# Group-norm statistics of a fused attention and convolution kernel: deviations as matmuls, squares by ScalarE, row sums in two parts

**Trace summary.** The page is one execution under the profiler, slowest core; times in us unless marked ns, Lnnn a source line. Parts: engine busy times, 40 slices in busy tenths (PEclk is TensorE's granted clock), DMA queues, the critical chain, the costliest instruction groups (busy, mean ns, idle before and its releaser), DMA issues.

```text
span 65.8 us, 2300 instructions
## 1 busy us (share of the span) xinstructions
PE 57.7 (88%) x979; PEld 45.9 (70%) x979; DVE 36.9 (56%) x97; ACT 24.5 (37%) x55; POOL 23.9 (36%) x44
## 2 busy tenths in 40 slices
PE   3999999988999999989969769999999999999400
PEld 3999999777794654779959669559795595347100
DVE  1085836699989458405655229904982027969700
ACT  0060129385004640405766628802222962003300
POOL 1078540000000029089783827841865000048000
PEclk9999999999999999999999999999999999999997
DMA  0799999999998002668767666531142302300494
GB/s 0 232 300 224 333 343 375 401 419 419 410 411 336 31 0 65 169 165 179 142 167 168 165 155 159 141 93 40 50 113 68 110 0 60 100 0 10 149 340 150
DMA packets 9330, 11.82 MB, mean 180 GB/s; under 512 B 1560, under 2 KB 7192, under 8 KB 9320
## 3 DMA queue, kind: packets, MB, share of 16 engines
q1 hardware_dynamic: 6392, 8.64, 39.3%
q0 software_dynamic: 1392, 1.92, 12.2%
q10 hardware_dynamic: 1536, 1.11, 5.5%
HBM read 6.94 MB, written 1.05 MB: 121 GB/s over the span
## 4 chain that ended last, share of the span: by engine, by line
PE 72%; DVE 8%; DMA 7%; issue 4%; ACTq 2%; ACT 1%; DVEq 0%
PE bank L764 30%; PE bank L676 16%; DMA cin<-abcA 7%; PE bank L788 4%; PE bank L800 3%; PE bank L734 3%; PE bank L777 3%; PE bank L792 3%; PE bank L772 3%; ACTq L300 2%; PE bank L730 1%; PE bank L738 1%; DVE x L667 1%; ACT abcA L437 1%; PE bank L724 1%
## 5 line engine op out<-in xcount | busy, mean ns | idle before, releaser
L764 PEld LDWEIGHTS bank<-cin,toep 64*64 64x64 f32 x784 | 19.7, 132 | 4.6 <-issue 4.6
L764 PE MATMUL bank<-cin,toep 64*64 64x104 f32 (+3 forms) x784 | 21.2, 259 | 2.0 <-issue 1.5
L676 PE MATMUL bank<-hot 128*128 128x128 f32 x94 | 15.5, 323 | 1.1 <-DVE hot L497 1.1
L279 POOL DMA_DIRECT2D dw<-cout x22 | 13.1, 600 | 6.7 <-ACT cout L465 5.5
L676 PEld LDWEIGHTS bank<-hot 128*128 128x128 f32 x94 | 14.2, 233 | 1.7 <-DVE hot L497 1.1
L621 DVE TENSOR_SCALAR cout<-bank,e_sb 128x128 f32<-128x128 f32 x14 | 4.9, 351 | 15.2 <-PE bank L764 15.1
L465 ACT ACTIVATE cout<-bank,e_sb 128x128 f32<-128x128 f32 x14 | 5.2, 368 | 13.2 <-PE bank L764 13.2
L300 POOL DMA_DIRECT2D cin<-abcA x3 | 2.0, 662 | 15.2 <-ACT abcA L437 15.2
L456 ACT ACTIVATE toep<-tcol,e_sb 128x224 f32<-128x224 f32 x16 | 6.7, 471 | 0.0
L401 POOL TENSOR_TENSOR h2b<-p,dw 64x256 f32<-64x256 f32 x3 | 2.2, 727 | 8.3 <-DMA dw<-cout 8.2
L500 DVE BATCH_NORM_STATS2 st<-x_sb 128x6 f32<-128x256 f32 x8 | 2.9, 417 | 3.2 <-DMA x_sb<-in_x 3.2
(11 more groups left out here) (119 smaller groups left out, 63.7 us busy)
## 6 DMA issues: line engine op xcount, KB each, us to landing
toep<-in_taps SPq DMA_DIRECT2D x10, 448.0 KB, 8.8
dw<-cout POOLq DMA_DIRECT2D x22, 64.0 KB, 3.0
cin<-abcB SPq DMA_DIRECT2D x12, 64.0 KB
out<-x SPq DMA_DIRECT2D x3, 256.0 KB, 2.4
x_sb<-in_x SPq DMA_DIRECT2D x4, 128.0 KB, 3.4
x_sb<-in_x ACTq DMA_DIRECT2D x4, 128.0 KB, 3.6
tcol<-in_narrow SPq DMA_DIRECT2D x1, 448.0 KB, 11.7
e_sb<-in_early SPq DMA_DIRECT2D x1, 404.5 KB, 4.7
```

Source lines behind the costliest of these rows:

```text
L279: eng.dma_start(target(r, i), cout[:, r * T + i, :]).then_inc(done, 16)
L676: mm(to[:, 0:C], hot[:, :], hot[:, :], start=True, stop=True)
L764: ins = mm(dst, toep[part, r, j, kx, :], src, start=(kx == TAP_ORDER[0]), stop=(kx == TAP_ORDER[-1]))
```

**Starting point.**

- measured time: 67.43 us, median of 2 runs (67.29 to 67.58)
- the profiled execution: 67.6 us
- its span in the profile: 65.8 us
- TensorE clock, mean granted: 0.994
- busy: PE / DVE / ACT / POOL: 57.7 / 36.9 / 24.5 / 23.9 us
- chain that ended last: PE / DVE / DMA: 72% / 8% / 7% of the span
- on that chain: line 764 / line 676: 30% / 16%

**Reference program.**

```python
# x: (8, 128, 16, 16)
x = x + L0(gn(x))    # gn: 32 groups of 4 channels, mean and variance over (4, 16, 16) of an image
x = x + L1(gn(x))
# L0: Q, K from the 16 means of 4x4 blocks; A = softmax(Q K^T / sqrt(128)) per image
#     V = x_flat @ Wv.T + bv, summed over each row of 16 pixels; out = A @ Vsum, repeated over the row
# L1: w_in 1x1 (128 -> 256), depthwise 7x7 on 224 channels, then three gated 1x1 products, w_out 1x1
```

**Change tried.**

- The matrix `gavg` gets a companion, `gavg` minus the identity. Two matmuls with them give the deviation of each image half from the group's mean in PSUM, and ScalarE squares it. Before, VectorE subtracted the mean and squared.
- GpSimd sums the first six images' rows before it waits for VectorE's column sums of the last two.
- Fillers go from (3, 6, 3, 2, 5, 7) to (0, 5, 3, 2, 4, 4).
- Small VectorE steps (`mdiff`, `msum`, `m2`, `vbias`, `xrow`) move from after the score maximum to before `k_sb` and the maximum.
- `v2` goes: the two parts of the second variance are added in PSUM by two matmuls. ScalarE makes `o_sb`.
- The first image's sum with its shift, `xo`, is made before `std2` is there, and only scaled after.
- ScalarE issues no DMAs into `cin`. GpSimd issues the second half of rounds 0 to 5, SyncE all else. VectorE evicts two of the four `abcB` banks instead of three, ScalarE the others.

```diff
-WARM = (3, 6, 3, 2, 5, 7)
+WARM = (0, 5, 3, 2, 4, 4)
-ACT_INPUTS = 3
-POOL_INPUTS = range(3, 10)
+POOL_INPUTS = range(6)
-DVE_INB = 3
+DVE_INB = 2
...
 # GpSimd
+            row_sums(0, len(POOL_CHUNKS) * IPC)
             pool.wait_ge(colsum_dve, 1)
+            row_sums(len(POOL_CHUNKS) * IPC, B)
...
 # ScalarE
+            act.wait_ge(dev_ps, 1)
+            nc.scalar.activation(dev2[:, :, :].rearrange("p b s -> p (b s)"), psD[:, 0:2 * B], ACT.Square,
+                                 scale=float(HW // 32)).then_inc(dev2_done, 1)
...
+            act.wait_ge(vbias_done, 1)
+            act.wait_ge(yrow_done, 1)
+            nc.scalar.activation(o_sb[:, :, :].rearrange("p b h -> p (b h)"), psO[:, 0:C], ACT.Identity,
+                                 bias=vbias[:, 0:1], scale=float(W)).then_inc(o_done, 1)
...
-            for r in range(ACT_INPUTS):
-                wait_inA(act)
-                send_in(act, r, 1, cin_in_act[r])
...
 # VectorE
+            nc.vector.tensor_scalar(within2[:, :, :], st[:, :, 2:6:3], 0.5, None, ALU.mult).then_inc(within2_done, 1)
             dve.wait_ge(mean_ps, 1)
-            link(nc.vector.tensor_tensor(dev[:, :, :], st[:, :, 1:6:3],
-                                         psM[:, 0:B].unsqueeze(2).to_broadcast([C, B, 2]), ALU.subtract))
-            nc.vector.scalar_tensor_tensor(dev2[:, :, :], dev[:, :, :], HW / 2.0, dev[:, :, :], ALU.mult, ALU.mult
-                                           ).then_inc(dev2_done, 1)
-            dve.wait_ge(rowsum_pool, 2)
+            dve.wait_ge(rowsum_pool, 4)
...
+            xo_there = mark(nc.vector.tensor_tensor(xo[:, :, :], x_sb[:, 0], ocen[:, 0, :].unsqueeze(2).to_broadcast([C, H, W]),
+                                                    ALU.add))
             dve.wait_ge(std2_done, 1)
             link(nc.vector.reciprocal(a2[:, :], std2[:, :]))
+            dve.wait_ge(dve_step, xo_there)
+            nc.vector.tensor_scalar(x1n[:, 0, :], xo[:, :, :].rearrange("p h w -> p (h w)"), a2[:, 0:1], None, ALU.mult
+                                    ).then_inc(x1n_done, 1)
             link(nc.vector.tensor_tensor(shift[:, :, :], ocen[:, :, :], a2[:, :].unsqueeze(2).to_broadcast([C, B, H]),
                                          ALU.mult))
...
 # TensorE
+            mm(psD[:, 0:2 * B], less_own, st[:, :, 1:6:3], start=True, stop=False)
+            mm(psD[:, 0:2 * B], gavg, st[:, :, 4:0:-3], start=False, stop=True).then_inc(dev_ps, 1)
             mm(psM[:, 0:B], gavg, st[:, :, 1], start=True, stop=False)
...
-            pe.wait_ge(v2_done, 1)
-            mm(psV[:, 0:B], gavg, v2[:, :], start=True, stop=True).then_inc(var2_ps, 1)
+            pe.wait_ge(within_done, 1)
+            mm(psV[:, 0:B], gavg, within[:, :], start=True, stop=False)
+            pe.wait_ge(yq_done, 1)
+            mm(psV[:, 0:B], gavg, yq[:, :], start=False, stop=True).then_inc(var2_ps, 1)
```

More of the change, by code:

```diff
@@ L100, in build @@
         x1n = sb("x1n", [C, B, HW])
-        g_sb = sb("g_sb", [C, C])
+        g_sb = sb("g_sb", [C, 2, C])
         e_sb = sb("e_sb", [C, E_N])
@@ L124, in build @@
         pairs = sb("pairs", [C, len(POOL_CHUNKS) * IPC, HW // 2])
-        dev = sb("dev", [C, B, 2])
         dev2 = sb("dev2", [C, B, 2])
+        within2 = sb("within2", [C, B, 2])
         rowsum2 = sb("rowsum2", [C, B, H // S, 2, S])
@@ L152, in build @@
         within = sb("within", [C, B])
-        vbias = sb("vbias", [C, 2])
+        vbias = sb("vbias", [C, 3])
         xrow = sb("xrow", [C, B, H])
@@ L158, in build @@
         yq = sb("yq", [C, B])
-        v2 = sb("v2", [C, B])
         std2 = sb("std2", [C, B])
@@ L162, in build @@
         shift = sb("shift", [C, B, H])
+        xo = sb("xo", [C, H, W])
         ob = sb("ob", [C, B, H])
@@ L166, in build @@
         bank = [ctx.enter_context(nc.psum_tensor(f"bank{i}", [C, CH], F32)) for i in range(8)]
-        psM, psV = bank[6], bank[7]
+        psM, psV, psD = bank[6], bank[7], bank[4]
         psQ, psK, psVt, psS = bank[0], bank[1], bank[2], bank[3]
@@ L186, in build @@
         pairs_done, colsum_pool, colsum_dve = sem("pairs_done"), sem("colsum_pool"), sem("colsum_dve")
+        dev_ps, within2_done = sem("dev_ps"), sem("within2_done")
         stats_done, mean_ps, dev2_done, var_ps = sem("stats_done"), sem("mean_ps"), sem("dev2_done"), sem("var_ps")
@@ L195, in build @@
         pT_ps, pT_done, o_ps = sem("pT_ps"), sem("pT_done"), sem("o_ps")
-        mean2_ps, v2_done, var2_ps = sem("mean2_ps"), sem("v2_done"), sem("var2_ps")
+        mean2_ps, within_done, yq_done, var2_ps = sem("mean2_ps"), sem("within_done"), sem("yq_done"), sem("var2_ps")
+        xrow_done, yrow_done = sem("xrow_done"), sem("yrow_done")
         vbias_done = sem("vbias_done")
@@ L206, in build @@
         p1_done = sem("p1_done")
-        cin_in_act = [sem(f"cin_in_act{r}") for r in range(ACT_INPUTS)]
         h0_done, pw0_ps, h1_done, pw1_ps, h2a_done = (
@@ L289, in wait_back @@
                     eng.wait_ge(dw_in_act, 16 * PER)
-        def by_act(r, j):
-            return r < ACT_INPUTS and j == 1
         def by_pool(r, j):
@@ L344, in _ @@
                 for j in range(T):
-                    if not by_act(r, j) and not by_pool(r, j):
+                    if not by_pool(r, j):
                         send_in(sp, r, j, cin_in[r * T + j])
@@ L371, in _, with row_sums @@
                                         ALU.add).then_inc(colsum_pool, 1)
+            def row_sums(lo, hi):
+                cs = colsum[:, lo:hi].rearrange("p b (u t s) v -> p (b u) t (s v)", t=2, s=S // 2)
+                rs = rowsum2[:, lo:hi].rearrange("p b u s v -> p (b u) s v")
+                nc.gpsimd.tensor_tensor(rs.rearrange("p n s v -> p n (s v)"), cs[:, :, 0], cs[:, :, 1], ALU.add
+                                        ).then_inc(rowsum_pool, 1)
+                pool.wait_ge(rowsum_pool, 1 if lo == 0 else 3)
+                nc.gpsimd.tensor_tensor(sums[:, 0, lo:hi].rearrange("p b (u v) -> p (b u) v", v=S), rs[:, :, 0], rs[:, :, 1],
+                                        ALU.add).then_inc(rowsum_pool, 1)
             pool.wait_ge(colsum_pool, len(POOL_CHUNKS))
+            row_sums(0, len(POOL_CHUNKS) * IPC)
             pool.wait_ge(colsum_dve, 1)
[L376 to L382, removed]
+            row_sums(len(POOL_CHUNKS) * IPC, B)
             for r in POOL_INPUTS:
@@ L386, in _ @@
                     wait_inA(pool)
-                elif r == ROUNDS_OF[2][0]:
-                    wait_inB(pool)
                 send_in(pool, r, 1, cin_in[r * T + 1])
@@ L407, in _ @@
                 load_image(act, b)
-            act.dma_start(g_sb[:, :], gavg).then_inc(gavg_in, 16)
+            act.dma_start(g_sb[:, :, :], gavg).then_inc(gavg_in, 16)
             act.wait_ge(gavg_in, 16)
-            nc.scalar.activation(warm[:, 0:1], g_sb[:, 0:1], ACT.Sqrt)
+            nc.scalar.activation(warm[:, 0:1], g_sb[:, 0, 0:1], ACT.Sqrt)
+            act.wait_ge(dev_ps, 1)
+            nc.scalar.activation(dev2[:, :, :].rearrange("p b s -> p (b s)"), psD[:, 0:2 * B], ACT.Square,
+                                 scale=float(HW // 32)).then_inc(dev2_done, 1)
             act.wait_ge(early_in, 16)
             act.wait_ge(var_ps, 1)
-            nc.scalar.activation(std[:, :], psV[:, 0:B], ACT.Sqrt, bias=ecol("eps"), scale=2.0 / HW).then_inc(std_done, 1)
-            nc.scalar.activation(warm[:, 1:2], g_sb[:, 0:1], ACT.Exp)
+            nc.scalar.activation(std[:, :], psV[:, 0:B], ACT.Sqrt, bias=ecol("eps"), scale=4.0 / HW).then_inc(std_done, 1)
+            nc.scalar.activation(warm[:, 1:2], g_sb[:, 0, 0:1], ACT.Exp)
             act.wait_ge(qk_ps, 1)
@@ L426, in _ @@
             nc.scalar.activation(vg_sb[:, :], psVG[:, 0:C], ACT.Copy, scale=float(W)).then_inc(vg_done, 1)
-            nc.scalar.activation(warm[:, 2:3], g_sb[:, 0:1], ACT.Sqrt)
+            nc.scalar.activation(warm[:, 2:3], g_sb[:, 0, 0:1], ACT.Sqrt)
+            act.wait_ge(vbias_done, 1)
+            act.wait_ge(yrow_done, 1)
+            nc.scalar.activation(o_sb[:, :, :].rearrange("p b h -> p (b h)"), psO[:, 0:C], ACT.Identity,
+                                 bias=vbias[:, 0:1], scale=float(W)).then_inc(o_done, 1)
             act.wait_ge(var2_ps, 1)
@@ L532, in _ @@
             link(nc.vector.tensor_reduce(sums[:, 1, :, :], colsum[:, :, :, :], AX_X, ALU.add))
+            nc.vector.tensor_tensor(mdiff[:, :], st[:, :, 1], st[:, :, 4], ALU.subtract)
+            nc.vector.tensor_tensor(msum[:, :], st[:, :, 1], st[:, :, 4], ALU.add)
+            nc.vector.tensor_tensor(m2[:, :], st[:, :, 2], st[:, :, 5], ALU.add)
             dve.wait_ge(early_in, 16)
+            for n, times in enumerate((W, W * H, 4 * W)):
+                nc.vector.tensor_scalar(vbias[:, n:n + 1], ecol("bv"), float(times), None, ALU.mult).then_inc(vbias_done, 1)
             dve.wait_ge(qk_ps, 2)
@@ L537, in _ @@
             link(centre(1))
+            dve.wait_ge(vbias_done, 3)
```

(45 more changed lines are left out.)

**Outcome.** Faster: a run takes 3.3% less time than it did.

In the first measurement the changed kernel took 66.63 us in the median of 11 runs (64.94 to 69.17), the kernel before 68.01 us of 10. The ratio, which leaves disturbed executions out on both sides, is 0.967, 95% interval 0.960 to 0.974; on 67.43 us that is 65.2. Measured a second time, beside another 11 runs of the kernel before, the changed kernel took 66.98 us against 67.59 in the median. For this one the ratio is worked out, from the executions nearest to each kernel's fastest: 65.26 and 65.36 against 66.35, 66.61, 66.89 and 67.33, or 65.31 / 66.80 = 0.978. Single executions scatter by more than the change is worth.

A forecast was written before the change was run, and what follows sets the result against it. One dependent chain up to about 28 us, then a convolution that is TensorE's own time and not altered. Terms 0.45 + 0.55 + 0.3 + 0.2 + 0.15 = 1.65 us off 67.43 gave 65.8 us, range 65.2 to 66.6.

The forecast's parts named there:

- First statistics: Ahead of the first Q matmul: variance some 0.3 us earlier by TensorE's deviation and ScalarE's square, four fillers fewer; 0.45 us.
- Softmax: Score maximum to pnorm: most small steps fill VectorE's earlier wait, ScalarE's exponential becomes the limit; 0.55 of 0.73 us.
- Second variance: Ahead of the second standard deviation: step v goes (0.18 us), its matmul takes the other part beforehand; 0.3 us.
- Images: After the second variance: fewer last fillers, image 0 needs only scaling, but image 1 waits for the shift; 0.2 us.
- Inputs: Convolution round 1: no longer held up 0.4 us by a ScalarE-issued input, but SyncE's half must land; 0.15 us.
- The rival: At the square: table loads before and after it, 1.28 us each, in the chain; about 68.3 us, held unlikely.

**Why the prediction was nearly right, and which of its terms were not.**

The forecast was 65.8 us, 1.65 us less than before, faster by over 2%. The first measurement gave a ratio of 0.967, 65.2 us on 67.43; a second one 0.978. The four terms ahead of the convolution were forecast at 1.50 us and made 1.36; 0.03 came between Q and the score maximum.

**The main cause.** The dependent chain from the last image's statistics to the first convolution round became 1.39 us shorter, 20.70 to 19.31 us, and 19.32 in a second trace of the changed kernel. This is what repeats from trace to trace. Of that, the new list of fillers put alone into the kernel before gave 0.41 us, the earlier place of the small VectorE steps alone 0.65, both together 0.97. The other 0.42 came with the rest of the change: the deviations by TensorE, the second variance in two matmuls, the early sum of image 0. None of these was put in alone; set against the trace with the two parts together, 0.08 us of the 0.42 lie ahead of Q, 0.20 between the probabilities and the second standard deviation and 0.19 behind it, less 0.05 ahead of the score maximum.

**First statistics, 0.45 forecast: 0.48 measured, for another reason.** The forecast let TensorE's deviations and ScalarE's square bring the variance forward by 0.3 us, and the fillers follow. The first standard deviation came 0.25 us earlier, and the fillers alone had brought it forward by 0.17: three of them stood in front of the variance's last matmuls. One filler fewer behind these let Q begin 0.28 us after its input was complete instead of 0.50. The first Q matmul came 0.39 us earlier with the fillers alone and 0.48 with everything. The new way of squaring is worth 0.1 us. The row sums in two parts do not show: the centred row sums were complete 2.31 us after the last statistics before, and even the earlier standard deviation was not there until 2.44.

**Softmax, 0.55: 0.54.** Score maximum to normalised probabilities fell from 1.55 to 1.01 us, also with the small VectorE steps moved alone. 0.73 us of small steps left that stretch, and the exponential became its limit, as forecast.

**Second variance, 0.3: 0.09.** This is the term that was mis-sized. From the normalised probabilities to the second standard deviation it took 3.78 us before and 3.69 after. The last steps did give 0.19 us (row values to standard deviation 1.93 to 1.74 us). But the probabilities now came before TensorE had run through V and two fillers, and the transpose stood behind these: probabilities to their transposed copy grew from 0.80 to 0.90 us, in all kernels with the new order. A step that is advanced meets the next engine's program.

**Images, 0.2: 0.25.** The first product with w_in came 0.47 us sooner after the standard deviation (1.50 to 1.03 us), but from there to round 0 it took 8.52 us instead of 8.30, since TensorE then waited for VectorE's images 1 to 3, 1.29 us on the chain. That image 1 would wait was forecast. With the fillers alone, without the early sum, the shorter list of last fillers gained nothing: TensorE stood 0.54 us waiting for image 0.

**Inputs, 0.15: 0.2 us or more at their place, none to be seen in the time.** The forecast was that round 1 would no longer wait for an input that ScalarE issued. That wait, 0.54 to 0.79 us in the five traces with ScalarE issuing, was gone in the three without. In its place stood 0.4 us ahead of round 2 in two of the three, so the first two waits together came to 0.34, 0.36 and nothing. GpSimd's inputs landed in 3.8 us, not in the 3.0 of the trace before. But the eleventh round's interval was 2.36, 1.79 and 0.99 us too long in the three, against 0 to 0.80 in the five; that the way of issuing does this was not shown. With the inputs issued as before the changed kernel took 66.94 us in the median and 65.31 at the lowest, as the changed kernel did (66.98 and 65.26 in its second measurement). The Trainium skill ("Trainium Kernel Development and Optimization", Key Constraints) says that the three issuing queues share the same 16 DMA engines and that issuing from several only saves the issue time; these times agree.

**The rival did not happen.** A table load ahead of the square and one behind it would have cost 2.56 us. The traces of the changed kernel have three loads, as before, and the square of 0.18 us between the first two.

**The step that was too simple.** The prediction took the convolution for TensorE's own time, so that what the chain saves comes off the end. In the traces TensorE's stops in the rounds added up to 2.1 to 4.8 us. From the last statistics to the end of VectorE's last step it took 55.10 us before and 54.99 in the first trace of the changed kernel, whose stops were 1.25 us longer than before, but 52.42 in its second, with stops 1.43 us shorter. These stops and the images explain the scatter between the two traces: 2.68 us fewer stops, less 0.61 us of later images, are 2.07, and the measured times differ by 1.98.

**What stays open.** 1.39 us are 0.979 of 67.43, and the second measurement's 0.978 agrees. The first measurement's interval, 0.960 to 0.974, asks for 1.8 to 2.7. The rest is not the inputs. The changed kernel ran alike in both measurements (lowest 64.94 and 65.26 us), the kernel before did not (67.29 in the first, 66.17 and 66.35 in two later ones), so at least part of the rest lies in how the kernel before ran that time; why it did is not shown. By the medians of all executions the two measurements give 0.980 and 0.991. In the other direction, the small VectorE steps moved alone shortened the chain by 0.65 us and measured 1.004 (0.995 to 1.014). Scatter of the stops would account for that too, but this was not shown.

Two numbers work against the gain and no run explains them. The measured time exceeds the span by 1.8 us in 30 executions of the kernel before and by 2.1 in 18 of the changed kernel. And TensorE's mean granted clock was 0.949 to 0.965 in 5 of those 18, which took 67.14 to 69.17 us (0.98 or more in the other 13), but never under 0.975 in the 30 of the kernel before. Fewer fillers may be the reason; no profile fell on such an execution.

**What to carry to other kernels.**

In a dependent chain over several engines, cost every independent step by what stands ahead of the chain's next step on the same engine; moving small steps into a wait that exists anyway gave 0.65 of 1.39 us here, and taking fillers away 0.41, while the rewritten arithmetic gave 0.1 us at its first place. Then ask what the advanced step meets on the next engine: half of the 0.19 us won at the second variance had been lost at a transpose behind fillers. Where executions scatter by 1 to 4 us, count from an event inside the trace (here the last statistics); that showed parts of 0.1 us which the times could not.

**What the runs showed of the hardware that was not expected.**

TensorE stops inside rounds, where its program has no wait. In the kernel before this was after 197 and 323 recorded matmuls of the convolution, in the changed kernel with its inputs as before after 207 and 333; the changed kernel has ten records fewer ahead (969 against 979), and with those put back the stop was after 323 again. The distance is 126 records, each with a weight load. The profile lists a DMA queue of kind "instruction". Over the span of the changed kernel, and in the 2.8 us of its longest stop (us 44 to 46.8):

```profile
q8 instruction: 7, 0.11, 0.8%
```

```profile
q8 instruction: 1, 0.02, 2.5%
```

7 packets of 0.11 MB are 16 KB each, and one of them moved in the 2.8 us in which TensorE stood for 2.12. So the stops are read as TensorE waiting for its next block of instructions, behind the convolution's own DMAs; that reading fits places, spacing and packets, and the stop that moved by ten records, but no run took the traffic away to test it. The Trainium skill ("Runtime: NRT & Kernel Launch", Instruction fetch mechanics) says that instructions come in blocks of 16 KiB, 256 instructions, over a DMA queue of the sequencer, and that crossing a block is mostly hidden. The size agrees and the spacing nearly (126 matmuls and 126 weight loads are 252); if the reading is right, hidden it was not, at up to 2.12 us a block, though in the second trace of the changed kernel the stop after some 333 records was 0.08 us.

The load of the constants landed 3.4 to 6.0 us after its issue. In the changed kernel's first trace it was there 0.2 us before the first square root needed it (8.67 and 8.88 us: issued at 4.57, landed 4.1 later); in the kernel with five more fillers at the start it held that root back by 1.27 us. A shorter chain has moved up to the next transfer.
